# Sums of squares in a second attention as two products of rounded squares and remainders, with the steps of four engines reordered

### What is the reference?

```python
def l2norm(x, eps=1e-12):
    return x / jnp.sqrt(jnp.sum(x * x, axis=-1, keepdims=True) + eps)
h = layernorm(x, ln_g, ln_b)
q = (h @ Wq).reshape(B, S, H, DH).transpose(0, 2, 1, 3)    # H = 16 heads, DH = 64
k = (h @ Wk).reshape(B, S, H, DH).transpose(0, 2, 1, 3)
v = (h @ Wv).reshape(B, S, H, DH).transpose(0, 2, 1, 3)
q = l2norm(q) * q_scale
k = l2norm(k) * k_scale
logits = jnp.einsum('bhid,bhjd->bhij', q, k) * QK_SCALE
logits = jnp.where(causal, logits, NEG_INF)
attn = jax.nn.softmax(logits, axis=-1)
out = jnp.einsum('bhij,bhjd->bhid', attn, v)
```

### What does the change do?

The squares are kept in 32 bits as before (`sq`). VectorE copies them to a rounded format (`sq_hi`), GpSimd subtracts that from the squares to a rounded remainder (`sq_lo`), and TensorE adds up two products of these with a rounded matrix of block ones. `sq_lo` lies on a buffer of the first attention, `sq_hi` in a part of the work area. The order within a step changes too: TensorE takes the norms behind the scores and the values' projection, ScalarE takes norms behind the load of the values and the squares directly behind the norms, VectorE takes the sums of the first head a step later and the epilogue's statistics behind the maxima, and GpSimd makes the remainder of pair p+3 behind the normalization of pair p.

```diff
@@ -98,6 +98,7 @@
         ident = sb("ident", [P, P])
         causal = sb("causal", [P, 2, P])
         blockones = sb("blockones", [P, P])
+        blocks = sb("blocks", [P, P], F32R)
         eps12 = sb("eps12", [P, 1])
 
 
@@ -117,7 +118,9 @@
 
 
         xh = sb("xh", [P, ST, P])
+        xT_at = (nc.sbuf_base + 31) // 32 * 32
         xT = sb("xT", [P, 2, S])
+        sq_lo = over("sq_lo", xT_at, [P, 2 * S], F32R)
 
         shared_at = (nc.sbuf_base + 31) // 32 * 32
         shared = sb("shared", [P, 3 * 4 * 3 * P])
@@ -137,6 +140,7 @@
         work = sb("work", [P, STK])
         ones2 = sb("ones2", [P, 1])
         fold = sb("fold", [P, STRIP])
+        sq_hi = over("sq_hi", work_at + (3 * H2 * D2 + 2 * S) * 4, [P, 2 * S], F32R)
         stk = over("stk", work_at, [P, NBUF, 2, H1 // 4, S], F32R)
         vpair = work[:, STK // 2:STK // 4 * 3].rearrange("p (a i c) -> p a i c", a=8, i=ST)
         oT2 = work[:, STK // 4 * 3:].rearrange("p (a s) -> p a s", s=S)
@@ -213,6 +217,7 @@
             sem("b_" + n) for n in ("xh", "hT_ps", "hT", "qk_ps", "sq", "n_ps", "ln", "rr", "k", "v_ps", "v"))
         b_s, b_m, b_exp, b_rec, b_pn, b_t, b_pT, b_pv, b_oT, b_y, b_link = (
             sem("b_" + n) for n in ("s", "m", "exp", "rec", "pn", "t", "pT", "pv", "oT", "y", "link"))
+        s_blocks, b_sq_hi, b_sq_lo = sem("s_blocks"), sem("b_sq_hi"), sem("b_sq_lo")
         b_mv, b_lnv, b_rstd = ([sem(f"b_{n}{i}") for i in range(3)] for n in ("mv", "lnv", "rstd"))
         b_h2n, b_h2T_ps, b_h2T, b_gl, b_glog, b_gexp, b_gate, b_res = (
             sem("b_" + n) for n in ("h2n", "h2T_ps", "h2T", "gl", "glog", "gexp", "gate", "res"))
@@ -402,6 +407,13 @@
                     if keep and p == 5 and t == 0:
                         b_keep_input(b - 1)
 
+            def b_low_squares(n):
+                pool.wait_ge(b_sq_hi, n + 1)
+                if n >= 1:
+                    pool.wait_ge(b_n_ps, n)
+                nc.gpsimd.tensor_tensor(sq_lo[:, :], sq[:, :, :].rearrange("p a s -> p (a s)"), sq_hi[:, :].bitcast(F32),
+                                        ALU.subtract).then_inc(b_sq_lo, 1)
+
             def b_keep_input(b):
                 pool.wait_ge(b_h2T, b + 1)
                 nc.gpsimd.tensor_copy(hTres[:, ds(b * S, S)], h2T[:, :]).then_inc(b_res, 1)
@@ -436,9 +448,13 @@
                 nc.gpsimd.tensor_tensor(fin[:, ch % 2, :, :], nrm, xres[:, ch * CW:(ch + 1) * CW].rearrange(
                     "p (i d) -> p i d", i=CT), ALU.add).then_inc(c_fin, 1)
 
+            for n in range(3):
+                b_low_squares(n)
             for b in range(NB):
                 for p in range(NP):
                     b_normalize(b, p, b > 0)
+                    if b * NP + p + 3 < NB * NP:
+                        b_low_squares(b * NP + p + 3)
                     if p in (2, 4):
                         expert_weights(b, p == 4)
                     if b == NB - 1 and p == 6:
@@ -716,11 +732,13 @@
             def b_norms(b, p, start, after_x):
                 if after_x:
                     pe.wait_ge(b_hT, b + 2)
-                pe.wait_ge(b_sq, b * NP + (p + 1))
+                pe.wait_ge(b_sq_lo, b * NP + (p + 1))
+                if start:
+                    pe.wait_ge(s_blocks, 1)
                 if not start:
                     pe.wait_ge(b_ln, b * NP + p)
-                nc.tensor.matmul(N2[:, :], blockones[:, :], sq[:, :, :].rearrange("p a s -> p (a s)"),
-                                 start=True, stop=True).then_inc(b_n_ps, 1)
+                nc.tensor.matmul(N2[:, :], blocks[:, :], sq_hi[:, :], start=True, stop=False)
+                nc.tensor.matmul(N2[:, :], blocks[:, :], sq_lo[:, :], start=False, stop=True).then_inc(b_n_ps, 1)
 
             def b_scores(b, p, first):
                 pe.wait_ge(b_k, b * NP + (p + 1))
@@ -791,11 +809,11 @@
                     turn = not first or p >= 1
                     ahead = p < NP - 2 or not last_batch
                     ab, ap = ahead_of(b, p, 2)
-                    if more:
-                        b_norms(nb, np_, False, p == NP - 2 and not last_batch)
                     b_scores(b, p, first)
                     if ahead:
                         b_project_v(ab, ap, first and p < 3)
+                    if more:
+                        b_norms(nb, np_, False, p == NP - 2 and not last_batch)
                     if turn:
                         b_turn_probs(*back(b, p, 1), 0, first and p == 1)
                     if ahead:
@@ -1012,6 +1030,8 @@
 
             def b_squares(b, p):
                 act.wait_ge(b_qk_ps, b * NP + (p + 1))
+                if not isinstance(b, int) or b * NP + p >= 1:
+                    act.wait_ge(b_sq_lo, b * NP + p)
                 nc.scalar.activation(sq[:, :, :], QK2[p % 2][:, :].rearrange("p (a s) -> p a s", a=2), ACT.Square).then_inc(b_sq, 1)
 
             def b_load_v(b, p):
@@ -1057,19 +1077,19 @@
                     ab, ap = (b, p + 2) if p < NP - 2 else (b + 1, p + 2 - NP)
                     if not first or p >= 3:
                         b_out(*((b, p - 3) if p >= 3 else (b - 1, p - 3 + NP)), first)
-                    if more:
-                        b_norms(nb, np_)
                     if not first:
                         b_epilogue_early(b - 1, p)
                     if ahead:
                         b_load_v(ab, ap)
+                    if more:
+                        b_norms(nb, np_)
+                    if ahead:
+                        b_squares(ab, ap)
                     b_exp_head(b, p, 0)
                     if not first:
                         b_epilogue_mid(b - 1, p)
                     if p in (0, 2) and not last_batch:
                         b_rsqrt(p // 2, b + 2)
-                    if ahead:
-                        b_squares(ab, ap)
                     if p == NP - 3 and not last_batch:
                         b_turned_x(b + 1)
                     b_exp_head(b, p, 1)
@@ -1123,6 +1143,9 @@
             link0(nc.vector.memset(blockones[:, :], 0.0))
             nc.vector.memset(blockones[0:D2, 0:D2], 1.0).then_inc(s_const, 1)
             nc.vector.memset(blockones[D2:P, D2:P], 1.0).then_inc(s_const, 1)
+
+            dve.wait_ge(s_const, 6)
+            nc.vector.tensor_copy(blocks[:, :], blockones[:, :]).then_inc(s_blocks, 1)
 
             def x_tile(b, i):
                 return xres[:, ds((b * ST + i) * P, P)]
@@ -1297,6 +1320,12 @@
                                                ALU.mult, ALU.mult)
                 nc.vector.tensor_tensor(khat[:, p % 2, :], QK2[p % 2][:, S:2 * S], rr[:, p % 2, 1, :], ALU.mult).then_inc(b_k, 1)
 
+            def b_high_squares(b, p):
+                dve.wait_ge(b_sq, b * NP + (p + 1))
+                if not isinstance(b, int) or b * NP + p >= 1:
+                    dve.wait_ge(b_n_ps, b * NP + p)
+                nc.vector.tensor_copy(sq_hi[:, :], sq[:, :, :].rearrange("p a s -> p (a s)")).then_inc(b_sq_hi, 1)
+
             def b_maxes(b, p, t):
                 h = 2 * p + t
                 dve.wait_ge(b_s, b * H2 + (h + 1))
@@ -1349,19 +1378,23 @@
                     more = p < NP - 1 or not last_batch
                     nb, np_ = (b, p + 1) if p < NP - 1 else (b + 1, 0)
                     pb, pp = (b, p - 1) if p >= 1 else (b - 1, NP - 1)
+                    ahead = p < NP - 2 or not last_batch
+                    ab, ap = (b, p + 2) if p < NP - 2 else (b + 1, p + 2 - NP)
+                    if not first or p >= 1:
+                        b_sums(pb, pp, 0)
+                    b_maxes(b, p, 0)
+                    b_maxes(b, p, 1)
+                    if not first or p >= 1:
+                        b_sums(pb, pp, 1)
+                        b_turned(pb, pp, 0)
                     if not first:
                         b_epilogue_early(b - 1, p, link)
                     if p in (0, 2) and not last_batch:
                         b_norm_x(b + 1, p, link)
-                    if not first or p >= 1:
-                        b_sums(pb, pp, 1)
-                    b_maxes(b, p, 0)
-                    b_maxes(b, p, 1)
-                    if not first or p >= 1:
-                        b_turned(pb, pp, 0)
-                    b_sums(b, p, 0)
                     if more:
                         b_normalize_qk(nb, np_)
+                    if ahead:
+                        b_high_squares(ab, ap)
                     if not first or p >= 1:
                         b_turned(pb, pp, 1)
                     if not first:
@@ -1369,7 +1402,9 @@
                     if p in (1, 3) and not last_batch:
                         b_norm_x(b + 1, 1 if p == 1 else 3, link)
 
+            b_high_squares(0, 0)
             b_normalize_qk(0, 0)
+            b_high_squares(0, 1)
 
             n_first = 3
             B_LINKS = n_first + 1 + 5
@@ -1382,6 +1417,7 @@
                 assert link.n == B_LINKS, (link.n, B_LINKS)
             link = Link(dve, b_link, (NB - 2) * B_LINKS + n_first)
```

(1 more changed line is left out.)

### What does the profiler show before the change?

How to read it: one execution, slowest core, us unless ns; L and a number is a source line. 1 busy time by engine, 2 the same in 40 slices (tenths; PEclk the granted TensorE clock), 3 DMA queues, 4 the chain that set the end, 5 groups by cost and what they waited for, 6 DMA issues and landing times.

```text
span 1404.1 us, 28613 instructions
## 1 busy us (share of the span) xinstructions
PE 1330.2 (95%) x9030; PEld 926.9 (66%) x9030; DVE 1026.8 (73%) x3961; ACT 1079.6 (77%) x2690; POOL 451.8 (32%) x557
## 2 busy tenths in 40 slices
PE   4999999979999999999999999999799999999994
PEld 2566666546666666666666666666587877787773
DVE  4788888737777777776776777676357788878886
ACT  2688888769888888888888888887487777777772
POOL 2122332124333343333333333333122233323323
PEclk8799999999999999999999999999799999999997
DMA  2000000020000000000000000000041212111200
GB/s 68 4 4 4 4 4 4 4 76 9 9 7 0 7 7 8 7 0 7 7 7 7 0 7 7 7 0 1 5 105 43 56 39 60 51 55 39 59 23 16
DMA packets 26626, 29.20 MB, mean 21 GB/s; under 512 B 2044, under 2 KB 16950, under 8 KB 26550
## 3 DMA queue, kind: packets, MB, share of 16 engines
q1 hardware_dynamic: 26550, 28.22, 7.3%
HBM read 25.46 MB, written 2.23 MB: 20 GB/s over the span
## 4 chain that ended last, share of the span: by engine, by line
PE 88%; DVE 6%; ACT 3%; issue 2%; POOL 1%; DMA 0%; POOLq 0%; SPq 0%; DVEq 0%; ACTq 0%
PE twin L847 11%; PE twin L858 10%; PE bank L722 8%; PE bank L752 7%; PE twin L742 7%; PE bank L712 6%; PE bank L612 5%; PE twin L765 4%; PE twin L703 4%; PE twin L733 4%; PE twin L704 4%; PE twin L731 4%; PE twin L551 4%; PE twin L545 3%; PE bank L619 1%
## 5 line engine op out<-in xcount | busy, mean ns | idle before, releaser
L400 POOL TENSOR_TENSOR shared<-shared,rblk 128x384 f32<-128x384 f32 x256 | 211.9, 828 | 436.3 <-DVE rblk L1315 436.3
L1099 ACT ACTIVATE twin<-twin,vcols 128x512 f32<-128x512 f32 x256 | 171.5, 670 | 83.7 <-PE twin L847 82.0
L1404 DVE TENSOR_TENSOR hid_lo<-twin,hid_hi 128x512 fp32r<-128x512 f32 x256 | 166.3, 686 | 64.5 <-ACT hid_hi L1106 59.6
L1175 DVE TENSOR_REDUCE nm<-twin 128x4 f32<-128x1024 f32 x128 | 156.8, 1225 | 51.5 <-PE twin L545 45.0
L1320 DVE COPY shared<-twin 128x384 f32<-128x384 f32 x256 | 142.2, 556 | 35.4 <-PE twin L742 35.3
L422 POOL TENSOR_TENSOR khat<-khat,rr 128x512 f32<-128x512 f32 x56 | 72.7, 1298 | 263.9 <-DVE rr L1421 263.9
L1106 ACT CAST hid_hi<-twin 128x512 fp32r<-128x512 f32 x256 | 147.6, 614 | 0.0
L949 ACT ACTIVATE hTres<-twin 128x1024 f32<-128x1024 f32 x128 | 131.7, 1030 | 19.5 <-PE twin L551 19.2
L742 PE MATMUL twin<-ident,shared 128*128 128x128 f32 x768 | 133.6, 283 | 3.2 <-POOL shared L400 1.8
L722 PE MATMUL bank<-sq,blockones 128*128 128x512 f32 x256 | 134.2, 606 | 2.1 <-ACT sq L1015 2.0
L1305 DVE CUSTOM_DVE_ANT_0 shared<-twin,causal 128x128 f32<-128x128 f32 x256 | 73.4, 287 | 76.6 <-issue 76.6
(11 more groups left out here) (165 smaller groups left out, 3127.9 us busy)
## 6 DMA issues: line engine op xcount, KB each, us to landing
work<-gates_t SPq DMA_DIRECT2D x64, 256.0 KB, 3.3
fin<-in_L_ffn_w SPq DMA_DIRECT2D x16, 256.0 KB, 2.8
xres<-in_L_attn_x SPq DMA_DIRECT2D x4, 512.0 KB, 6.0
out<-fin SPq DMA_DIRECT2D x8, 256.0 KB, 2.4
stk<-nmT SPq DMA_DIRECT2D x64, 8.0 KB
wqkvo<-in_L_ffn_Wq SPq DMA_DIRECT2D x1, 512.0 KB, 4.4
wqkvo<-in_L_ffn_Wk SPq DMA_DIRECT2D x1, 512.0 KB, 6.1
wqkvo<-in_L_ffn_Wv SPq DMA_DIRECT2D x1, 512.0 KB, 5.2
```

The source lines that it names most:

```text
L400: nc.gpsimd.tensor_tensor(pr, pr, rblk[:, p % 2, t, :].unsqueeze(2).broadcast_to([P, 3, P]), ALU.mult).then_inc(b_pn, 1)
L1099: nc.scalar.activation(HB[c][:, :], HB[c][:, :], ACT.Gelu_apprx_tanh, bias=vcols[:, b1_at:b1_at + 1], scale=1.0).then_inc(c_gelu, 1)
L1175: nc.vector.tensor_reduce(dst, SR[:, :].rearrange("p (t i s) -> p t i s", t=2, i=ST), X_AXIS, ALU.max, negate=True).then_inc(a_max, 1)
L1404: nc.vector.tensor_tensor(hid_lo[:, s % 2, c, :], HB[c][:, :], hid_hi[:, s % 2, c, :].bitcast(F32), ALU.subtract).then_inc(c_lo, 1)
```

### What were the times without the change?

| | |
|---|---|
| median of 3 runs | 1406.04 us (1405.92 to 1412.99) |
| profiled execution, its own time | 1405.86 us |
| its span | 1404.1 us |
| granted TensorE clock, mean of the span | 0.976 of full speed |
| busy: TensorE, weight loads, VectorE, ScalarE, GpSimd | 95%, 66%, 73%, 77%, 32% |
| window 400 to 600 us: TensorE, VectorE, ScalarE, GpSimd busy | 200.0, 142.7, 164.8, 73.6 us |
| products of sums of squares (L722): instructions, first and last start | 256, at 301.6 and 982.0 us |

### What happened to the run time?

Change in run time: +5.2%.

The changed kernel takes 1479.91 us (median of 4 runs, 1479.13 to 1481.47) beside 1406.26 us for the kernel before: a ratio of 1.0523, with a 95% interval of 1.0504 to 1.0542. The profiled execution took 1480.43 us, its span is 1478.6 us.

The account below looks back on a forecast made before the run. TensorE set the pace before; afterwards a loop through four engines, about 4.8 us, was to limit plain steps. Of at most 0.40 us a step, a mean of 0.17 was taken: 22 us off, 1384 us, range 1358 to 1414.

Parts of the forecast that it names:

- the sum of squares takes 0.46 us for 0.86: On TensorE's chain, two rounded products of 0.23 us each replace the 0.86 us product: at most 0.40 us saved a step.
- plain steps: Steps without epilogue work on TensorE, 4.83 us before: gain almost nothing; steps with epilogue work gain the 0.40 us.
- through the scores and the projection that take 1.49 us: The other way round the loop through four engines, by TensorE's scores and values' projection: about 4.5 us.
- The terms that it did have: Parts of the loop: logarithm and exponential about 0.69 us each, two VectorE scalings about 0.42 each, rounding copy 0.5.
- The circle through GpSimd's subtraction: From one product of sums to the next, through logarithm, exponential, scalings, rounding copy and GpSimd's 1.28 us subtraction: about 4.8 us.
- the unlikely case: GpSimd's subtraction and VectorE's copy hold each other up, VectorE's statistics add fully: mean step 5.45 us, 1418 us; slower 0.18.
- the 51 us that the shorter products could give: Upper bound: 0.40 us a step over 128 steps if TensorE still set the pace everywhere, giving 1355 us.
- The chance of 0.66 for faster: Whole kernel: faster by over 0.5% with 0.66; within 0.5% had 0.16, slower 0.18.

### Why was the prediction wrong?

The kernel became slower by 74 us (1406 to 1480), and the prediction gave 22 us faster (1384, range 1358 to 1414). The main cause is the new order of the steps. With that order and the old single product the kernel took 1482.7 us: 76 us over the kernel before, as much as the whole loss. 48 of these 76 us come from one move, the norms behind the values' projection on TensorE and behind the load of the values on ScalarE: with that alone put back the time fell to 1434.5 us. The other 28 us come from the rest of the order (squares ahead of the exponentials, VectorE's reciprocals and statistics later); which part wasn't separated.

The split itself came out even, and not because it did nothing. In the new order the shorter products gave 38 us (1482.7 to 1444.4 us, with the remainder's subtraction cut to one of 512 columns), and the whole subtraction took 35 of them back (1479.9). What the split would do in the old order wasn't run.

Point by point:

- That the sum of squares takes 0.46 us for 0.86 was right: in the chain of waits the two products hold 0.47 us. The prediction gave plain steps almost nothing of it; in the new order a step without epilogue work fell from 5.53 to 5.09 us by the split, and steps 2, 4 and 6 of a batch of eight grew by 0.2 to 0.6 us.
- The prediction put one circle of waits, "through the scores and the projection that take 1.49 us", at "about 4.5 us", and took the 4.8 us of another through GpSimd for the limit of a plain step, as long as the 4.83 us of before. This is the step that failed. The sum through the projection went from product to logarithm, exponential, scaling, scores, projection, and took each as ready to run. It left out that the projection waits for ScalarE's copy of an older output out of the same PSUM bank, that this copy stands behind ScalarE's last exponentials, and that the logarithm now stands behind the load of what was projected. The true circle is ScalarE's own list with 0.80 us of waiting for TensorE in it: 5.09 us in a plain step (4.87 before). ScalarE's wait ahead of the load is 52.4 us in 400 us of the changed kernel, 51.2 us with the order alone, and its idle time there 2.6 us with the norms put back.
- The terms that it did have were near. The logarithm took 0.69 us; the exponential took 0.63 us, where the prediction had 0.69, and the scaling of q 0.47, where it had 0.42; its row showed only the logarithm and the scaling of k. The rounding copy took 0.42 us for the 0.5 estimated.
- The circle through GpSimd's subtraction: the engine was right, the path was not, nor was its place as the only limit. In a plain step the remainder was ready half a microsecond before TensorE asked for it (507.92 for 508.40 us). What the 1.27 us delay is the normalization of the probabilities, which TensorE then waits for. It does so in two ways. In some steps GpSimd's work holds VectorE's scalings, and the reciprocals that the normalization needs stand behind them. In one step of eight (step 6) it is GpSimd's queue: a normalization whose reciprocals were ready at 580.21 us started at 581.91, as the second of two subtractions ahead of it ended, and TensorE waited 0.43 us for it. The Trainium skill, in "PSUM — Partial Sum Buffer", section "Engine vs sequencer instructions", says that the queues of ScalarE, VectorE and GpSimd are strictly first in, first out; this case's trace agrees, by those two times.
- That GpSimd's subtraction and VectorE hold each other up was named, but as the unlikely case and with 1418 us. It happens: of VectorE's two scalings of the next input one takes 1.01 to 1.07 us beside GpSimd's work in the changed kernel and 0.34 us with the subtraction cut. By the lengths of the steps, holds of this kind are some 22 of the subtraction's 35 us; that is an estimate from the traces.
- The two circles hide each other. Moving ScalarE's copy of the older output ahead of its last exponentials gave 24 us (1455.6), cutting the subtraction 35 us (1444.4), both 77 us (1402.5). Only then, with the remainders left out, was the kernel as fast as before and 4 us faster. A plain step then takes 4.53 us, near the 4.5 of the sum that left the copy out (that the same circle sets it isn't shown); but step 4 of a batch stays at 5.94 us for 5.05 and step 2 at 8.59 for 8.40, so even there the order takes most of the 51 us that the shorter products could give.

The chance of 0.66 for faster rested on the saving on the busiest engine. That an engine is busy all the time says that it is the limit in the old order; it says nothing about the room that a new order leaves.

### What carries over to other kernels?

When a change reorders a software pipeline, write down for each engine its list of one step with all its waits, those that free a buffer too, and go round every circle in it; a wait for a shared PSUM bank is as much an edge as one for data. A saving counts only in the steps whose longest circle it lies on: here the shorter products took 0.4 us off a plain step even in the slow order, and the subtraction that they need gave it back in other steps. Where two circles are nearly as long as one another, take each away alone and both together, since a single edit shows only the difference to the next one.

### What did the runs show of the hardware that was not expected?

VectorE's scaling is held until GpSimd is about done, rather than slowed at a steady rate. In the changed kernel's timeline VectorE's two scalings start while GpSimd subtracts:

```profile
506.65 1.27 POOL L414 TENSOR_TENSOR sq_lo<-sq,sq_hi 128x512 fp32r<-128x512 f32 x1 [2.53 <-DVE sq_hi L1327]
...
506.99 1.27 DVE L1165 TENSOR_SCALAR tmp<-xres,mv,rstd 128x128 f32 x2
```

The subtraction ends at 507.92 us and the pair of scalings at 508.26. The first scaling takes 1.02 us, the second 0.34, the time of one that runs alone; undisturbed, a pair takes 0.59 us. In the kernel with the copy moved ahead the pair starts 0.62 us into the subtraction rather than 0.34, the first scaling takes 0.74 us, and the pair again ends 0.34 us after the subtraction. So the end follows GpSimd's end and not the length of the overlap, which a steady slowing would not give. GpSimd's subtraction, which started first, shows no lengthening, 1.27 us. Where GpSimd starts second it is GpSimd that loses a little: its rounding of the experts' weights takes 1.13 us when it starts 0.10 us into a scaling, and 1.04 us in the kernel before and with the subtraction cut. The Trainium skill, in "SBUF — State Buffer", section "Who interferes with whom", says that a VectorE instruction in one of its two-port modes, which a scaling of this kind can enter, and a GpSimd instruction exclude each other for the whole instruction, the one that started first going on. The trace agrees as to who is held; a held scaling ends only 0.08 us after GpSimd's recorded end, less than the 0.34 us that it takes alone, so that it is held for the whole of GpSimd's recorded time isn't shown, and that the port is the reason was not tested by itself.
